# Whole padded rows as one run of 406 columns in the products of two 3x3 convolutions

## The chip, the cores and the metric

The kernel is one program on the 8 NeuronCores of one Trainium2 chip, four cores to a die. The time is the device time of the slowest core, in microseconds (us).

## The reference

x is (32, 64, 56, 56) in f32 and goes through four layers. The change lies in the first:

```python
w1b, w2b = sign(w1), sign(w2)                         # 3x3, 64 -> 64 channels, padding 1
out = relu(_batchnorm(_conv3x3(x, w1b), gamma1, beta1))
out = _batchnorm(_conv3x3(out, w2b), gamma2, beta2)   # mean and variance over images and pixels
x = relu(out + x)
```

The second layer is a state-space scan (Mamba) over 4 groups of 16 channels, the third a grouped bottleneck of 1x1, 3x3 and 1x1 convolutions with a residual, the fourth four directional scans with a kernel 9 wide along rows and columns. All is f32.

## The kernel before

The mean and variance of the batch norms run over all 32 images, so every core computes both convolutions for all of them (`ALL` = 32), and keeps its own 4 images (`N`) for the later layers. The work has stages, separated by barriers over the engines: convolution 1 (`conv_pe(pe, sa, 0)`), convolution 2 (`conv_pe(pe, sbm, 1)`), the scan with the third layer and a part of the fourth, then the rest of the fourth.

An image lies as pairs of rows: the 128 partitions are 64 channels times two rows (odd and even), and 28 (`HALF`) pairs of 56 pixels. With its padding it is 29 rows of 58 elements (`xpad`). A 3x3 convolution in this layout takes three kx and two row offsets `ab`: six products with a 128x128 weight of signs. Each input is split in a high fp32r part and a low remainder (`xparts[:, b, part]`), so a result takes 12 matmuls that accumulate in one PSUM bank. An image is cut in four quarters (`QT`) of seven rows (`QR`), `QN` = 392 results; `ps` has eight banks, and buffer b = n % 2 takes four of them. In all 32 x 4 x 12 x 2 = 3072 matmuls, at line L262. Each is preceded by its own load of weights.

VectorE (`convs_dve`) splits the next image ahead of quarter 0 (`split_high`, L281, a cast) and of quarter 2 (`split_low`, L286, a subtraction), and after the 12 products of a quarter copies the bank to `yout` (L303) and takes its statistics (L304, `bn_stats`), which frees the bank (`psum_free`). In convolution 1 every image is copied, and ScalarE's queue stores it to memory (L1084); in convolution 2 only the core's own four are. The first image of each convolution is split in four pieces of rows (`FIRST_ROWS`, `split_first`, L271 and L273), so that the products can begin early; SyncE loads these pieces in convolution 1 (L910), and ScalarE makes them from `yout` by the norm and relu in convolution 2 (L1111). The signs of the weights are made by ScalarE at L1080. `keep_warm` (L239) issues bf16 matmuls on a tile of zeros ahead of a stage.

Outside these two stages, the names that follow are used: `spread_du` (L602) multiplies `stack` (fp32r, 448 contiguous elements) by a 128x128 selection, L446 is a plain f32 product of 448 contiguous elements, L847 and L863 are product and addition of a step of the fourth layer, L755 a copy out of PSUM.

Of the kernel before, what the change touches and what calls it, by code (L numbers as in the profile page):

```python
# [73 lines left out]
def build(nc, x_pairs, x_own, pack_a, pack_c, pack_r, pack_d, pack_s, out):  # L74
# [3 lines left out]
    QT = 4  # L78
    QR = HALF // QT
    QN = QR * W  # L80
    T = 448
    TR = T // W
    KT = HW // T
# [12 lines left out]
    with ExitStack() as ctx:  # L96
        def sem(name):
            return ctx.enter_context(nc.semaphore(name))
# [34 lines left out]
        with ExitStack() as m:  # L133
            wa = sb(m, "wa", [P, na])
            signs = sb(m, "signs", [P, 2, 6, P], F32R)
            xpad = sb(m, "xpad", [P, 2, HALF + 1, W + 2])
            xparts = sb(m, "xparts", [P, 2, 2, HALF + 1, W + 2], F32R)
            yin = sb(m, "yin", [P, 2, PIX])
            yout = sb(m, "yout", [P, 2, PIX])
            stats = sb(m, "stats", [P, ALL * QT, 6])  # L140
# [51 lines left out]
            "dbu_done", "scan_done", "prod_done", "y_summed", "y_gated", "out_mm", "out_evac", "mix_mm", "mix_copied",  # L192
            "mixed", "bias_step", "bias_ready", "conv_done", "conv_evac", "edged")}
        first_in = [sem(f"a_first_in{q}") for q in range(QT)]
        conv1_in, warm_ready = sem("conv1_in"), sem("warm_ready")
        ln_loaded = [sem("c_ln_loaded0"), sem("c_ln_loaded1")]
        spread_in = [sem(f"c_spread_in{i}") for i in range(UN)]

# [40 lines left out]
                pe.matmul(ps[:, bank, 0:256], warm[:, 0:P], warm[:, 0:256], start=True, stop=True)  # L239


        FIRST_ROWS = [(q * QR + min(q, 1), (q + 1) * QR + 1) for q in range(QT)]

        def splits(n):

# [2 lines left out]
        def conv_pe(pe, s, layer):  # L248
            pe.wait_ge(s["weights_ready"], 1)
            for n in range(ALL):  # L250
                b = n % 2
                pe.wait_ge(s["split"], splits(n) if n else 1)
                for q in range(QT):
                    if n == 0 and q:
                        pe.wait_ge(s["split"], q + 1)

                    if n >= 2:
                        pe.wait_ge(s["psum_free"], (n - 2) * QT + q + 1)
                    for kx in range(3):
                        for ab in range(2):  # L260
                            for part in range(2):
                                mm = pe.matmul(ps[:, b * QT + q, 0:QN], signs[:, layer, kx * 2 + ab, :],  # L262
                                               xparts[:, b, part, q * QR + ab:q * QR + ab + QR, kx:kx + W],
                                               start=(kx + ab + part == 0), stop=(kx + ab + part == 4))
                    mm.then_inc(s["conv_done"], 1)

        def split_first(v, s, ready):
            for q, (first, end) in enumerate(FIRST_ROWS):
                v.wait_ge(*ready(q))
                high, low, src = (*(xparts[:, 0, part, first:end, :] for part in range(2)), xpad[:, 0, first:end, :])  # L270
                v.tensor_copy(high, src).then_inc(s["high"], 1)  # L271
                v.wait_ge(s["high"], q + 1)
                v.tensor_tensor(low, src, high.bitcast(F32), ALU.subtract).then_inc(s["split"], 1)  # L273

        def split_high(v, s, n, ready):
            b = n % 2
            v.wait_ge(*ready(n))

            if n >= 2:
                v.wait_ge(s["conv_done"], (n - 1) * QT)  # L280
            v.tensor_copy(xparts[:, b, 0, :, :], xpad[:, b, :, :]).then_inc(s["high"], 1)  # L281

        def split_low(v, s, n):
            b = n % 2
            v.wait_ge(s["high"], splits(n))
            v.tensor_tensor(xparts[:, b, 1, :, :], xpad[:, b, :, :], xparts[:, b, 0, :, :].bitcast(F32), ALU.subtract)\  # L286
                .then_inc(s["split"], 1)

        def convs_dve(v, s, ready, copied, free):

            for n in range(ALL):
                b = n % 2
                for q in range(QT):
                    if q == 0 and n + 1 < ALL:
                        split_high(v, s, n + 1, ready)
                    if q == 2 and n + 1 < ALL:
                        split_low(v, s, n + 1)
                    v.wait_ge(s["conv_done"], n * QT + q + 1)
                    if copied(n):

                        if q == 0 and free(n):
                            v.wait_ge(s[f"stored{b}"], free(n))
                        v.tensor_copy(yout[:, b, q * QN:(q + 1) * QN], ps[:, b * QT + q, 0:QN]).then_inc(s["out_ready"], 1)  # L303
                    v.bn_stats(stats[:, n * QT + q, :], ps[:, b * QT + q, 0:QN]).then_inc(s["psum_free"], 1)  # L304

        def batch_stats(v, s, g0, scale, shift):
            n = [0]
# [679 lines left out]
        def _(pe):  # L987
            pe.wait_ge(warm_ready, 1)
            keep_warm(pe, 7, WARM_A)
            conv_pe(pe, sa, 0)  # L990

            pe.wait_ge(sa["psum_free"], (ALL - 1) * QT)
# [200 lines left out]
        @block.vector  # L1193
        def _(v):
            v.memset(warm[:, :], 0.0).then_inc(warm_ready, 1)
            split_first(v, sa, lambda q: (first_in[q], 16))
            convs_dve(v, sa, lambda n: (sa[f"in_loaded{n % 2}"], (n + 1) // 2 * 16),
                      lambda n: True, lambda n: n // 2 * 16)
            batch_stats(v, sa, 0, SCALE1, SHIFT1)
            barrier(v, 1)  # L1200
            split_first(v, sbm, lambda q: (sbm["padded"], (q + 1) * 2))

            v.wait_ge(pack_c_in, 32)
            for s in range(2):
                for k in range(4):
                    v.tensor_tensor(wtap[:, s, k, :], wrs("conv_in", s, P), wrs("taps", k, P), ALU.mult)
            v.tensor_copy(seld[:, :, :], wrs("select_d").rearrange("p (b m) -> p b m", m=P))
            v.wait_ge(S["wdt_mm"], 1)
            v.tensor_copy(wdt[:, :], ps[:, 7, 0:P]).then_inc(S["ready"], 1)
            convs_dve(v, sbm, lambda n: (sbm["padded"], splits(n) * 2), kept, lambda n: 32 if n >= 4 else 0)  # L1210
            batch_stats(v, sbm, 2, SCALE2, SHIFT2)
            barrier(v, 2)

            ln_sum(v, 0)
            mix_copy(v)
            ln_sum(v, 1)

            v.memset(xn[:, :, 0:3], 0.0)
            v.memset(xpad3[:, :, 0:H + 2:H + 1, :], 0.0)
            v.memset(xpad3[lo, :, 1:H + 1, 0:1], 0.0)  # L1220
            v.memset(xpad3[hi, :, 1:H + 1, HALF:HALF + 1], 0.0).then_inc(S["ready"], 1)
            mix_place(v)

            v.wait_ge(S["mixed"], 1)
            log_over(v, 0)
            log_neg(v, 0)
            v.memset(ps[:, DU_BANK:DU_BANK + 4, 1:2], 0.0)
            v.memset(ps[:, DU_BANK:DU_BANK + 4, T + 2:T + 3], 0.0)
            low_part(v, 0)
            mix_bias(v)  # L1230
            ln_sum(v, 2)
            for j in range(LEAD["drive"]):
                drive(v, 0, j)
            log_over(v, 1)
            log_neg(v, 1)
            for tile in range(TILES):
                for j in range(UN):
                    n, i = later(tile, j + LEAD["drive"])
                    if n < TILES:
                        drive(v, n, i)  # L1240
                    scan(v, tile, j)
                    for name in DVE_AT.get(j, ()):
                        if name == "gate":
                            if tile:
                                gate(v, tile - 1)
                        elif name == "low":
                            if tile + 1 < TILES:
                                low_part(v, tile + 1)
                        elif name == "ln_sum":
                            if tile in STARTED:  # L1250
                                ln_sum(v, STARTED[tile])
                        elif name == "edges":
                            if tile > CONV_LAG and (tile - CONV_LAG) % N == 0:
                                correct_edges(v, (tile - CONV_LAG) // N - 1)
                        elif name.startswith("row"):
                            m = step_in(tile, int(name[3:]))
                            if m:
                                scan_add(v, 0, m)
                        elif tile + 2 < TILES:
                            (log_over if name == "over" else log_neg)(v, tile + 2)  # L1260
            scan_add(v, 0, EARLY + 1)
            gate(v, TILES - 1)
            for m in range(EARLY + 2, EARLY + LATE + 1):
                scan_add(v, 0, m)
            correct_edges(v, KT - 1)
            ended(v)
            for d, m in WALK[EARLY + LATE:]:
                scan_add(v, d, m)
# [172 lines left out]
```

## Time and profile before

| | |
|---|---|
| median of 3 runs | 1726.55 us (1726.22 to 1727.43) |
| the profiled execution, device time | 1727.4 us |
| its span on the slowest core | 1725.6 us (cores 1720.0 to 1725.6 us) |
| mean granted TensorE clock of the cores | 0.966 to 0.971 of full |
| TensorE busy, share of the span | 1527.9 us, 89% |
| weight loads busy | 1136.2 us, 66% |
| VectorE busy | 1238.7 us, 72% |
| ScalarE, GpSimd busy | 751.6 us, 533.2 us |
| HBM traffic over the span | 117 GB/s |

The profile records one execution on every core; the span is the time from the first to the last instruction of a core. PE is TensorE's matmuls, PEld its weight loads, which overlap them, DVE is VectorE, ACT ScalarE. Matmuls are pipelined: a matmul's duration is longer than the distance to the start of the next one. The stages of the two convolutions reach from 7.8 to about 293 us and from 305.7 to about 589 us.

### The profile page before, as it was taken

To read this page: it belongs to the slowest core of one execution; us is meant where nothing else is said; L and a number is where in the kernel's file an instruction comes from. 1 tells how busy PE (TensorE), PEld (TensorE's weight loads), DVE (VectorE), ACT (ScalarE), POOL (GpSimd) and SP (SyncE) were. 2 spreads that over 40 slices of the span, in tenths; PEclk is the share of its full clock that TensorE was granted. 3 is DMA by queue.
4 is the path that set the end of the run, shared out by engine and by line. 5 is a ranking of instruction groups with operands and counts; after the bars stand their busy time and mean duration, and the time that the engine had idled before them with its cause. 6 is when DMAs were issued, how large, how long until landed. Compare 5 with 4: busy or idle time off the path is not lost.

```text
span 1725.6 us, 22430 instructions; the slowest of 8 cores (1720.0 to 1725.6 us)
## 1 busy us (share of the span) xinstructions
PE 1527.9 (89%) x8114; PEld 1136.2 (66%) x8114; DVE 1238.7 (72%) x1878; ACT 751.6 (44%) x1316; POOL 533.2 (31%) x302
## 2 busy tenths in 40 slices
PE   8999998999999978887888888988888788888887
PEld 8999998999999833333444444444444366666666
DVE  6777777765555459999999999999999951111111
ACT  0000000543333176866777676767777423322111
POOL 0000000000000037676666766667766630000000
PEclk9999999999999998898999999999999999999999
DMA  6755553362222056767666576756758500000000
GB/s 196 251 192 184 184 185 125 81 162 94 94 93 97 1 133 162 186 150 181 176 150 185 141 184 160 185 153 164 180 139 201 165 1 1 1 1 1 12 33 33
DMA packets 113887, 216.40 MB, mean 125 GB/s; under 512 B 27888, under 2 KB 100464, under 8 KB 113776
## 3 DMA queue, kind: packets, MB, share of 16 engines
q1 hardware_dynamic: 108880, 188.41, 41.0%
q10 hardware_dynamic: 4896, 26.56, 3.9%
q8 instruction: 64, 1.05, 0.3%
q14 instruction: 47, 0.39, 0.1%
HBM read 165.13 MB, written 36.93 MB: 117 GB/s over the span
## 4 chain that ended last, share of the span: by engine, by line
PE 51%; DVE 25%; issue 21%; ACT 1%; DMA 1%; SPq 0%; DVEq 0%; PEldq 0%; POOL 0%; PEld 0%; ACTq 0%; POOLq 0%
PE ps L262 33%; PE ps L847 14%; DVE ps L615 13%; DVE pv L863 4%; DVE da L629 2%; DVE ds L544 1%; DVE ds L538 1%; DVE parts L567 1%; PE ps L649 1%; PE ps L432 1%; DVE yg L657 1%; PE ps L602 1%; PE ps L700 1%; DVE R L726 0%; DVE bn L316 0%
## 5 line engine op out<-in xcount | busy, mean ns | idle before, releaser
L262 PE MATMUL ps<-xparts,signs 128*128 128x392 f32 x3072 | 569.0, 347 | 3.6 <-ACT signs L1080 3.6
L262 PEld LDWEIGHTS ps<-xparts,signs 128*128 128x128 f32 x3072 | 568.1, 189 | 4.4 <-ACT signs L1080 4.1
L638 POOL TENSOR_TENSOR room<-da,bsp 128x896 f32<-128x896 f32 x224 | 449.6, 2007 | 230.0 <-DVE da L629 189.9
L629 DVE TENSOR_TENSOR_SCAN da<-da,ps 128x449 f32<-128x449 f32 (+1 forms) x448 | 480.3, 1072 | 0.0
L602 PE MATMUL ps<-stack,seld 128*128 128x448 f32 x448 | 231.4, 521 | 121.8 <-DVE da L629 111.5
L602 PEld LDWEIGHTS ps<-stack,seld 128*128 128x128 f32 x448 | 87.5, 196 | 343.2 <-DVE da L629 297.5
L615 DVE TENSOR_TENSOR ps<-ps,bsp 128x448 f32<-128x448 f32 x448 | 272.2, 608 | 5.2 <-PE ps L602 5.0
L607 ACT ACTIVATE da<-da,nega 128x448 f32<-128x448 f32 x448 | 272.1, 662 | 2.8 <-DMA da<-delta_copy 2.1
L847 PE MATMUL ps<-pv,early 128*128 128x112 f32 x1650 | 225.8, 282 | 51.6 <-DVE pv L863 51.0
L847 PEld LDWEIGHTS ps<-pv,early 128*128 128x128 f32 x1650 | 196.6, 191 | 95.8 <-DVE pv L863 94.9
L863 DVE SCALAR_TENSOR_TENSOR pv<-ps,R 128x112 f32<-128x112 f32 x220 | 67.9, 309 | 263.1 <-PE ps L847 263.1
L304 DVE BATCH_NORM_STATS2 stats<-ps 128x6 f32<-128x392 f32 x256 | 145.1, 567 | 107.1 <-PE ps L262 107.1
L1278 POOL MEMSET stack<- 64x3584 f32 x1 | 3.1, 3084 | 597.6 <-PEq L175 597.6
L1111 ACT ACTIVATE xpad<-yin,bn 64x1568 f32<-64x1568 f32 x60 | 102.2, 1703 | 151.1 <-DVE xparts L286 123.5
L303 DVE COPY yout<-ps 128x392 f32<-128x392 f32 x144 | 81.3, 565 | 74.4 <-PE ps L262 73.6
L649 PE MATMUL ps<-room,wc 128*32 128x448 f32 x896 | 127.2, 623 | 0.9 <-POOL room L638 0.9
L286 DVE TENSOR_TENSOR xparts<-xpad,xparts 128x1682 fp32r<-128x1682 f32 x62 | 117.4, 1894 | 0.0
L1092 ACT ACTIVATE nega<-wc 128x16 f32<-128x16 f32 x1 | 0.2, 216 | 262.6 <-DVE yout L303 262.6
L432 PE MATMUL ps<-xn,wtap 128*128 128x448 f32 x224 | 107.7, 589 | 0.2 <-ACT xn L526 0.2
L700 PE MATMUL ps<-xpad,lw 128*128 128x224 f32 (+2 forms) x336 | 81.8, 370 | 0.0
L847 PEld LDWEIGHTS ps<-pv,ws_down 128*128 128x128 f32 x550 | 68.9, 195 | 14.0 <-issue 8.8
L847 PE MATMUL ps<-pv,ws_down 128*128 128x112 f32 x550 | 72.7, 279 | 2.5 <-DVE pv L863 2.5
(121 smaller groups left out, 1212.4 us busy)
## 6 DMA issues: line engine op xcount, KB each, us to landing
da<-delta_copy SPq DMA_DIRECT2D x448, 224.0 KB, 5.2
xpad<-in_x_pairs SPq DMA_DIRECT2D x31, 841.0 KB, 4.7
y_pairs<-yout ACTq DMA_DIRECT2D x30, 784.0 KB, 4.6
yin<-y_pairs SPq DMA_DIRECT2D x30, 784.0 KB, 4.3
stack<-parts SPq DMA_DIRECT2D x224, 56.0 KB, 3.8
delta_copy<-dlt SPq DMA_DIRECT2D x28, 224.0 KB, 2.0
y_nchw<-yout SPq DMA_DIRECT2D x8, 392.0 KB, 5.5
early<-in_x_own SPq DMA_DIRECT2D x14, 224.0 KB, 5.9
```

The lines of the kernel that those rows point to most:

```text
L262: mm = pe.matmul(ps[:, b * QT + q, 0:QN], signs[:, layer, kx * 2 + ab, :], xparts[:, b, part, q * QR + ab:q * QR + ab + QR, kx:kx + W], st ...
L286: v.tensor_tensor(xparts[:, b, 1, :, :], xpad[:, b, :, :], xparts[:, b, 0, :, :].bitcast(F32), ALU.subtract)\
L304: v.bn_stats(stats[:, n * QT + q, :], ps[:, b * QT + q, 0:QN]).then_inc(s["psum_free"], 1)
L432: mm = pe.matmul(tmp_bank(("u", tile)), wtap[:, i % 2, k, :], span(xn[:, i // 2], kt % 2 * T + k, T, kt % 2), start=(k == 0), stop=(k == 3))
L602: pe.matmul(drives(j % 4), seld[:, j // GR, :], stack[:, n % 2, j % GR, :], start=True, stop=True).then_inc(S["du_spread"], 1)
L607: a.activation(elements(j, 1, n), elements(j, 1, n), ACT.Exp, scale=nega[:, j:j + 1])\
L615: v.tensor_tensor(du, du, bsp[:, n % 2, 0, :], ALU.mult).then_inc(S["dbu_done"], 1)
L629: v.tensor_tensor_scan(a, a, d, start, ALU.mult, ALU.add).then_inc(S["scan_done"], 1)
L638: g.tensor_tensor(prod[:, j % 8:j % 8 + 2, :], elements(j, 2, n), bsp[:, n % 2, 1:2, :].to_broadcast([P, 2, T]), ALU.mult).then_inc(S["pro ...
L649: mm = pe.matmul(ps[DI * grp:DI * (grp + 1), Y_BANK, 0:T], wcs("reduce_n", b, DI), prod[:, (b * GR + grp) % 8, :], start=False, stop=(b == 3))
L847: mm = pe.matmul(scan_bank(m), scan_weights(d, s), pv[:, (m - 1) % 4, :, s:s + HALF], start=(s == 0), stop=(s == KS - 1))
L863: v.scalar_tensor_tensor(line(m), scan_bank(m).rearrange("p (n j) -> p n j", j=HALF), 0.0, current(d, position(d, m)), ALU.max, ALU.add).t ...
```

## The change

Each matmul of the two convolutions reads one contiguous run of `QX` = 7 x 58 = 406 elements, which begins at row `q * QR + ab` and column `kx`, instead of seven rows of 56 at a pitch of 58, and writes 406 columns of its bank. The two columns at the end of each row are products across a row's end; they are not read: `conv_rows` views the bank as seven rows of 58 and takes 56 of each. The last run of an image reaches two elements beyond its padded rows, so `xparts` gets two more elements per part, which VectorE sets to zero once and for which TensorE waits (`slack_zeroed`). The first quarter's products now touch nine rows, not eight, so `FIRST_ROWS` gives 0-9, 9-16, 16-23, 23-29 for 0-8, 8-15, 15-22, 22-29.

```diff
+    XW = W + 2
+    QX = QR * XW
+    XN = (HALF + 1) * XW
...
-            xparts = sb(m, "xparts", [P, 2, 2, HALF + 1, W + 2], F32R)
+            xparts = sb(m, "xparts", [P, 2, 2, XN + 2], F32R)
...
-        FIRST_ROWS = [(q * QR + min(q, 1), (q + 1) * QR + 1) for q in range(QT)]
+        FIRST_ROWS = [(q * QR + 2 * min(q, 1), min((q + 1) * QR + 2, HALF + 1)) for q in range(QT)]
...
-                                mm = pe.matmul(ps[:, b * QT + q, 0:QN], signs[:, layer, kx * 2 + ab, :],
-                                               xparts[:, b, part, q * QR + ab:q * QR + ab + QR, kx:kx + W],
+                                at = (q * QR + ab) * XW + kx
+                                mm = pe.matmul(ps[:, b * QT + q, 0:QX], signs[:, layer, kx * 2 + ab, :],
+                                               xparts[:, b, part, at:at + QX],
                                                start=(kx + ab + part == 0), stop=(kx + ab + part == 4))
...
+        def padded_rows(n, part, first=0, end=HALF + 1):
+            return xparts[:, n % 2, part, first * XW:end * XW].rearrange("p (r w) -> p r w", w=XW)
+
+        def conv_rows(n, q):
+
+            return ps[:, n % 2 * QT + q, 0:QX].rearrange("p (r w) -> p r w", w=XW)[:, :, 0:W]
...
-            v.tensor_copy(xparts[:, b, 0, :, :], xpad[:, b, :, :]).then_inc(s["high"], 1)
+            v.tensor_copy(padded_rows(n, 0), xpad[:, b, :, :]).then_inc(s["high"], 1)
...
-            v.tensor_tensor(xparts[:, b, 1, :, :], xpad[:, b, :, :], xparts[:, b, 0, :, :].bitcast(F32), ALU.subtract)\
+            v.tensor_tensor(padded_rows(n, 1), xpad[:, b, :, :], padded_rows(n, 0).bitcast(F32), ALU.subtract)\
...
-                        v.tensor_copy(yout[:, b, q * QN:(q + 1) * QN], ps[:, b * QT + q, 0:QN]).then_inc(s["out_ready"], 1)
-                    v.bn_stats(stats[:, n * QT + q, :], ps[:, b * QT + q, 0:QN]).then_inc(s["psum_free"], 1)
+                        v.tensor_copy(yout[:, b, q * QN:(q + 1) * QN].rearrange("p (r w) -> p r w", w=W), conv_rows(n, q))\
+                            .then_inc(s["out_ready"], 1)
+                    v.bn_stats(stats[:, n * QT + q, :], conv_rows(n, q)).then_inc(s["psum_free"], 1)
...
             keep_warm(pe, 7, WARM_A)
+            pe.wait_ge(slack_zeroed, 1)
             conv_pe(pe, sa, 0)
...
             v.memset(warm[:, :], 0.0).then_inc(warm_ready, 1)
+            v.memset(xparts[:, :, :, XN:XN + 2].bitcast(F32), 0.0).then_inc(slack_zeroed, 1)
```

## Rows read from the trace of the kernel before

**Rows 1.** The page: span, chain by line, and the convolutions' groups

```profile
span 1725.6 us, 22430 instructions; the slowest of 8 cores (1720.0 to 1725.6 us)
...
PE ps L262 33%; PE ps L847 14%; DVE ps L615 13%; DVE pv L863 4%; DVE da L629 2%; DVE ds L544 1%; DVE ds L538 1%; DVE parts L567 1%; PE ps L649 1%; PE ps L432 1%; DVE yg L657 1%; PE ps L602 1%; PE ps L700 1%; DVE R L726 0%; DVE bn L316 0%
...
L262 PE MATMUL ps<-xparts,signs 128*128 128x392 f32 x3072 | 569.0, 347 | 3.6 <-ACT signs L1080 3.6
L262 PEld LDWEIGHTS ps<-xparts,signs 128*128 128x128 f32 x3072 | 568.1, 189 | 4.4 <-ACT signs L1080 4.1
```

**Rows 2.** The chain in order of time: start us, us, what

```profile
7.84 285.45 PE ps L262 x1536
...
306.02 283.18 PE ps L262 x1536
```

**Rows 3.** Windows: us, busy (xcount) PE, PEld, DVE, ACT, POOL, PEclk, DMA, GB/s

```profile
25.00:290.00 265.00, 265.00 (x1442) 264.90 (x1441) 204.18 (x299) 0.43 (x2) 0.00 (x0) 1.00 0.55 196
320.00:580.00 260.00, 260.00 (x1415) 259.90 (x1414) 153.75 (x193) 95.35 (x56) 0.00 (x0) 1.00 0.33 100
```

**Rows 4.** Tile xparts, 50 to 290 us: duration ns min/median/max, starts

```profile
L262 PE MATMUL ps<-xparts,signs x1306: 341/346/352, 49.7 to 290.0; 128*128 128x392 f32 x187
```

**Rows 5.** Line L262, 8.4:12.9 and 305.7:306.7 us, and the window 300.2:306.7

```profile
L262 PE MATMUL ps<-xparts,signs x15: 528/528/695, 7.8 to 12.6; 128*128 128x392 f32 x15
L262 PEld LDWEIGHTS ps<-xparts,signs x14: 330/330/330, 8.3 to 12.6; 128*128 128x128 f32 x14
...
L262 PE MATMUL ps<-xparts,signs x3: 512/528/675, 305.7 to 306.5; 128*128 128x392 f32 x3
...
300.20:306.70 6.50, 5.13 (x23) 3.95 (x24) 3.70 (x12) 4.99 (x7) 0.00 (x0) 0.50 0.00 0
```

**Rows 6.** A product of L446: in the timeline (start us, us), and its durations

```profile
669.13 0.92 PE L446 MATMUL ps<-u,wdt 128*128 128x448 f32 x2
...
L446 PE MATMUL ps<-u,wdt x2: 539/539/539, 669.1 to 669.5; 128*128 128x448 f32 x2
```

**Rows 7.** Timeline of core 3, three windows: first two of four, third, fourth

```profile
628.56 0.65 PE L602 MATMUL ps<-stack,seld 128*128 128x448 f32 x2 [3.28 <-DMA stack<-parts]
...
629.04 0.37 PE L602 MATMUL ps<-stack,seld 128*128 128x448 f32 x1
...
629.25 0.36 PE L602 MATMUL ps<-stack,seld 128*128 128x448 f32 x1
```

**Rows 8.** Line L602, first four matmuls, on core 0 and core 5

```profile
L602 PE MATMUL ps<-stack,seld x4: 362/366/443, 627.2 to 627.9; 128*128 128x448 f32 x4
...
L602 PE MATMUL ps<-stack,seld x4: 363/368/446, 630.2 to 630.9; 128*128 128x448 f32 x4
```

**Rows 9.** Timeline: the weight loads of one step of L847

```profile
1403.13 1.19 PEld L847 LDWEIGHTS ps<-pv,ws_down 128*128 128x128 f32 x10 [0.73 <-issue]
```

**Rows 10.** Timeline: the first piece's split in both layers, and what follows

```profile
3.60 0.40 DVE L271 CAST xparts<-xpad 128x464 fp32r<-128x464 f32 x1 [2.59 <-DMA xpad<-in_x_pairs]
4.04 0.64 DVE L273 TENSOR_TENSOR xparts<-xpad,xparts 128x464 fp32r<-128x464 f32 x1
6.94 0.84 ACT L1080 ACTIVATE signs<-wa 128x768 fp32r<-128x768 f32 x1 [4.92 <-DMA wa<-in_pack_a]
...
303.58 0.64 DVE L273 TENSOR_TENSOR xparts<-xpad,xparts 128x464 fp32r<-128x464 f32 x1
...
305.67 2.60 PE L262 MATMUL ps<-xparts,signs 128*128 128x392 f32 x10
```

**Rows 11.** Groups of VectorE over the whole span: busy us, mean ns | idle before

```profile
L304 DVE BATCH_NORM_STATS2 stats<-ps 128x6 f32<-128x392 f32 x256 | 145.1, 567 | 107.1 <-PE ps L262 107.1
...
L303 DVE COPY yout<-ps 128x392 f32<-128x392 f32 x144 | 81.3, 565 | 74.4 <-PE ps L262 73.6 <-DMA y_pairs<-yout 0.9
L863 DVE SCALAR_TENSOR_TENSOR pv<-ps,R 128x112 f32<-128x112 f32 x220 | 67.9, 309 | 263.1 <-PE ps L847 263.1
...
L755 DVE COPY room<-ps 128x325 f32<-128x325 f32 x1 | 0.5, 488 | 0.0
```

More of the change, by code:

```diff
@@ L194, in build @@
         first_in = [sem(f"a_first_in{q}") for q in range(QT)]
-        conv1_in, warm_ready = sem("conv1_in"), sem("warm_ready")
+        conv1_in, warm_ready, slack_zeroed = sem("conv1_in"), sem("warm_ready"), sem("slack_zeroed")
         ln_loaded = [sem("c_ln_loaded0"), sem("c_ln_loaded1")]
@@ L269, in split_first @@
                 v.wait_ge(*ready(q))
-                high, low, src = (*(xparts[:, 0, part, first:end, :] for part in range(2)), xpad[:, 0, first:end, :])
+                high, low, src = (*(padded_rows(0, part, first, end) for part in range(2)), xpad[:, 0, first:end, :])
                 v.tensor_copy(high, src).then_inc(s["high"], 1)
```

## The prediction

> **What bounds the kernel now.** I began with the page [rows 1]: the 3072 matmuls of L262, the products of both 3x3 convolutions, keep TensorE busy for 569.0 of 1725.6 us, and the chain that ended last spends 33% of the span on them. The reader is to see that no other group of that size lies on the chain. The chain in order of time [rows 2] puts them in two unbroken pieces, x1536 from 7.84 us and x1536 from 306.02 us. The windows in the middle of those pieces [rows 3] show TensorE busy all the time at a granted clock of 1.00. They give the spacing: 1442 + 1415 = 2857 matmuls touch 525 us, and one lasts 346 ns [rows 4], so (525.0 + 2 x 0.346) / 2857 = 184.0 ns from start to start. Every nanosecond of that spacing is worth 3.07 us of span, because no wait in these stretches hides it. VectorE and the DMA have room there (204.18 of 265 us busy; DMA share 0.55).
>
> So the question is only what the spacing is made of. 392 columns at 2.4 GHz are 163.3 ns; 20.7 ns are left, and the rows have to say whether they belong to the seven pieces, to the columns, or to the matmul.
>
> **The rows that divide the 20.7 ns.** Four comparisons.
>
> First, the clock. In the first microseconds the weight loads of the same matmul start 0.33 us apart (x14 from 8.3 to 12.6, 4.3 / 13), and 392 / 1.2 GHz is 0.327 us. That this is the lower clock shows in the matmuls' 528 ns: the second layer's first three have it too, in a stretch with a granted clock of 0.50 [rows 5]. At 1.2 GHz the seven pieces cost nothing. The extra exists only at 2.4 GHz, so it is something that feeds the array and keeps up with half speed.
>
> Second, the other type. The plain f32 product of 448 columns in one run is two instructions of 539 ns that together take 0.92 us, so 0.38 us apart, where 2 x 448 columns at 2.4 GHz are 373.3 ns [rows 6]. With a type that takes twice as long for a column there is no extra to speak of. I set 1.6 ns as the fixed cost of a matmul, an estimate within that rounding; with 0 in its place the sum below moves by half a microsecond. The fp32r matmul at full clock is the special case.
>
> Third, and this decides: the trace has fp32r matmuls with one contiguous run of 448 columns, back to back and at full clock. The first four drives of the scan stage (L602, core 3) start at 628.56, ..., 629.04 and 629.25 us. The first two end at 628.56 + 0.65 = 629.21, the third at 629.41 and the fourth at 629.61 [rows 7]. Starts are 0.21 us apart and ends 0.20. On six cores the four stand back to back. Their durations are 362 to 368 ns in all but the first [rows 8], which show the first and the fifth of the six; less the 346 - 184 = 162 ns by which a duration exceeds the spacing, this is 200 to 206. I take 203.5 ns. 448 columns at 2.4 GHz are 186.7 ns: a contiguous run is also 16.8 ns late. So most of the extra does not belong to the pieces.
>
> Fourth, the weight loads. Their busy row is as full as the matmuls' (264.90 of 265 us) at 189 ns each [rows 1, 3], which looks like a bound. But ten f32 loads of the same 128x128 size fit into 1.19 us beside the short matmuls of L847 [rows 9], (1.19 - 0.19) / 9 = 111 ns apart. They wait for the matmuls here, not the other way round.
>
> **The change part by part.**
>
> *The products (conv_pe).* No matmul is added or removed. Each goes from 392 columns in seven pieces to 406 in one. With a rate r per column, 1.6 ns per matmul and p per piece, the two fp32r spacings are 448 r + 1.6 + p = 203.5 and 392 r + 1.6 + 7 p = 184.0. These give p = 0.94 ns and r = 0.4486 ns. Then 406 r + 1.6 + p = 184.7 ns: the fourteen pad columns cost 6.3 ns, the six pieces fewer give back 5.6, and +0.7 ns x 3072 = **+2.1 us** remains. The bounds of this term: if all that is late in the contiguous row belongs to the matmul and nothing to the column, 406 / 2.4 + 16.8 = 186.0 ns, +2.0 ns, +6.1 us. If the contiguous spacing is really 202 ns, the low reading of row and median, the same two equations give p = 1.2, r = 0.445 and 183.3 ns, -2.1 us.
>
> The Trainium skill (TensorE: Matmul & The Clock Gate, Back-to-back issue gap) gives N / 2.4 + 2.5 ns for a warm matmul, whatever the shape of what it reads. By it the 392 columns would take 165.8 ns where this trace has 184.0, so trace and page differ and the trace decides; and the change would add 5.8 ns a matmul, which is the second rival below.
>
> *The cold matmuls.* Some 16 + 3 run at 1.2 GHz. There 14 columns cost 11.7 ns: **+0.2 us**, at most.
>
> *The first image (FIRST_ROWS, the memset of the two slack columns).* The first piece has 9 rows for 8, 522 elements for 464. Cast and subtraction of 464 elements take 0.40 and 0.64 us, so 58 more are at most 0.05 + 0.08 us [rows 10]. In layer 1 this and a memset of eight elements lie ahead of the signs, which end at 7.78 us, while the split was over at 4.68. In layer 2 the first split ends at 304.22 and TensorE takes up its first product at 305.67, after its keep-warm matmuls, so 1.4 us cover it. Nothing; without the cover 0.1 to 0.3 us. The pieces after it begin and end a row later, and TensorE has twelve half-speed matmuls (3.9 us) on a piece ahead of the next. The first DMA is one row longer on the same queue; it lands before 3.60 us, against the signs' weights at 6.94.
>
> *The readers of PSUM (convs_dve).* The copy and the statistics still take 392 elements, now as seven rows of 56 at a pitch of 58. No row shows these two so. An image of 48 matmuls lasts 8.83 us, and VectorE is busy for 204.18 / 265 of it, 6.8 us [rows 3]. The nearest rows: the addition of L863 takes 309 ns for 112 elements in four pieces, and the contiguous PSUM copies of 392 and 325 elements (565 and 488 ns [rows 11], 1.15 ns an element) continue to 243 ns for 112. So four pieces cost at most 0.07 us and seven 0.12, on eight reads 0.9 us an image: 7.7 us, still below 8.83. Bounds: nothing, and 0.12 us on each of the two reads at the end of each layer, which are on the path (0.5 us in all). I take **0**.
>
> *The split writes* stay contiguous. The part stride moves from 1682 to 1684 elements, and casts and subtractions keep their counts.
>
> Sum: 2.1 + 0.2 = +2.3 us. The profiled execution took 1727.4 us with a span of 1725.6; the median of the runs is 1726.55, 0.85 below it. 1726.55 + 2.3 = **1728.8 us**.
>
> **The rivals.**
>
> *The pieces own the extra.* If the contiguous row of L602 is late for a cause of its own (few in a row, with ACT and DMA at work beside it) and a sustained run isn't, all of 184.0 - 163.3 - 1.6 = 19.1 ns belongs to seven pieces, 2.7 each. Then 406 columns take 169.2 + 1.6 + 2.7 = 173.5 ns: -10.5 ns x 3072 = -32 us, 1694 us. For it speaks that cold matmuls and plain f32, with time to spare, hide the pieces; against it the same 362 to 368 ns on six cores, the fourth in line as late as the second [rows 7, 8]. Half of it would be 1711 us.
>
> *The columns are paid and nothing comes back.* If the extra is no matter of pieces (a cost of each matmul, or of each line of memory read, of which a run of 406 touches as many as seven of 56), 14 / 2.4 = 5.8 ns are added: 189.8 ns, +17.9 + 0.2 us, 1744.7 us. This is the rival on the slower side; it decides once six pieces give back less than 5 ns of their 5.6. For it speaks that the spacing is 184.0 in both layers and that a contiguous run is late too; against it that 448 columns would then be 207.4 ns, the top of what was read. The Trainium skill (SBUF — State Buffer, Door 1: The DMA port swizzle) says that each access that crosses to a new 16-byte line pays: seven rows of 56 f32 touch 101 to 105 lines and one run of 406 touches 102, which would leave the extra where it is; no row here shows it by itself.
>
> *VectorE becomes the bound.* It has 8.83 - 6.8 = 2.0 us an image to spare, 0.25 us on each of eight PSUM reads. If the pitch makes a read slower by more than that (45%), the first layer slows: at double, 8 x 0.56 + 6.8 = 11.3 us for 8.83, some 30 images, +74 us, 1801 us. Nothing in the rows comes near it.
>
> **How the numbers follow.** Chances: the forecast 0.60 (its own range 1724.5 to 1733), the pieces own it, in whole or in good part, 0.21, columns paid in full 0.15, VectorE 0.04. A difference within 0.2% (3.45 us) is about what a measurement of this kernel can't tell from none. The forecast's case puts most of its chance there, but its upper bound of +6.3 lies outside: of its 0.60, 0.05 faster, 0.36 same, 0.19 slower. So faster 0.26, same 0.36, slower 0.38. The range goes up to include the full price of the columns, 1746, and down to 1703, more than half of the pieces' rival, which leaves out some 0.1 below and 0.05 above.
>
> **What the changed profile would show.** L262 with x3072, one run of 406; in the middle of a layer some 1436 matmuls in the first window of [rows 3] where 1442 were, and a duration near 347 ns. About 336 ns and 1530 matmuls say that the pieces owned the extra, 352 ns and 1398 that the columns were paid in full. The copy and the statistics within 0.12 us of their 565 and 567 ns [rows 11], with the wait for PE ahead of them as before. A wait of L262 for VectorE would make me wrong by the third rival. The prediction fails if four matmuls in a row don't stand for fifteen hundred.

## The result and the profile after

The changed kernel is slower by 0.25%: its ratio to the kernel before is 1.0025 (95% interval 1.0015 to 1.0034), +4.3 us on 1726.6 us. The forecast was +2.3 us. The profiled execution took 1729.82 us with a span of 1728.0 us. Comparisons here leave out the executions in which one die showed a lower granted clock; of one version below that left two (1719.3 and 1720.5 us), so it is given without a ratio.

The page of the changed kernel, the lines that answer to [rows 1] and [rows 11]; L266 is the matmul that was L262, L316 and L314 are the statistics and the copy:

```profile
span 1728.0 us, 22431 instructions; the slowest of 8 cores (1723.9 to 1728.0 us)
...
L266 PE MATMUL ps<-xparts,signs 128*128 128x406 f32 x3072 | 572.9, 349 | 4.0 <-ACT signs L1093 4.0
L266 PEld LDWEIGHTS ps<-xparts,signs 128*128 128x128 f32 x3072 | 571.6, 189 | 5.2 <-issue 4.4
...
L316 DVE BATCH_NORM_STATS2 stats<-ps 128x6 f32<-128x392 f32 x256 | 145.1, 567 | 109.2 <-PE ps L266 109.2
...
L314 DVE COPY yout<-ps 128x392 f32<-128x392 f32 x144 | 81.3, 565 | 76.3 <-PE ps L266 75.3
```

The group is 3.9 us busier than in [rows 1]. The readers of PSUM kept their 567 and 565 ns: a pitch of 58 costs them nothing. The chain in order of time (start us, us, what) answers to [rows 2]:

```profile
8.20 287.10 PE ps L266 x1536
...
308.23 285.51 PE ps L266 x1536
```

The pieces grew by 1.7 and 2.3 us, 4.0 together, which is the whole of the difference within its interval. The mean over the eight cores, from the first start to the last end of a layer's matmuls, grew by 2.2 us in each layer, 4.4 together, and what lies between and behind the two layers changed by less than 0.5 us. The windows of [rows 3]:

```profile
25.00:290.00 265.00, 265.00 (x1431) 264.70 (x1430) 203.16 (x297) 0.43 (x2) 0.00 (x0) 1.00 0.55 195
320.00:580.00 260.00, 260.00 (x1403) 259.71 (x1402) 151.76 (x191) 96.28 (x57) 0.00 (x0) 1.00 0.34 100
```

TensorE is never idle here, at the same granted clock, and 1431 matmuls fit where 1442 did. (525.0 + 2 x 0.348) / 2834 = 185.5 ns. From the first and the last start of an unbroken stream of some 1460 matmuls, the spacing is 184.10 ns before and 185.49 after, on every core and in both layers. So +1.39 ns x 3072 = +4.3 us: the time went into the spacing. The first piece's split took 0.43 + 0.70 us for 0.40 + 0.64, under the same cover as before:

```profile
3.83 0.43 DVE L282 CAST xparts<-xpad 128x522 fp32r<-128x522 f32 x1 [2.81 <-DMA xpad<-in_x_pairs]
4.30 0.70 DVE L284 TENSOR_TENSOR xparts<-xpad,xparts 128x522 fp32r<-128x522 f32 x1
7.26 0.84 ACT L1093 ACTIVATE signs<-wa 128x768 fp32r<-128x768 f32 x1 [5.24 <-DMA wa<-in_pack_a]
...
305.92 0.70 DVE L284 TENSOR_TENSOR xparts<-xpad,xparts 128x522 fp32r<-128x522 f32 x1
...
307.88 1.36 PE L266 MATMUL ps<-xparts,signs 128*128 128x406 f32 x3
```

### The profile page after: what moved, and what is told of

Same layout as the page of the kernel before. It is cut to its first block, busy times and chain, and to the rows that moved or that the text cites. A ratio compares the mean times of both kernels' runs of the same rounds, so it can differ in the third digit from the quotient of the medians.

```text
span 1728.0 us, 22431 instructions; the slowest of 8 cores (1723.9 to 1728.0 us)
## 1 busy us (share of the span) xinstructions
PE 1532.5 (89%) x8114; PEld 1137.2 (66%) x8114; DVE 1238.6 (72%) x1879; ACT 752.4 (44%) x1316; POOL 533.3 (31%) x302
## 4 chain that ended last, share of the span: by engine, by line
PE 50%; DVE 25%; issue 22%; ACT 1%; DMA 0%; DVEq 0%; PEldq 0%; PEld 0%; POOL 0%; SPq 0%; ACTq 0%; POOLq 0%
PE ps L266 33%; PE ps L859 14%; DVE ps L627 14%; DVE pv L875 4%; DVE da L641 2%; DVE ds L556 1%; DVE parts L579 1%; DVE ds L550 1%; DVE yg L669 1%; PE ps L444 1%; DVE R L738 0%; PE ps L712 0%; PE ps L661 0%; DVE bn L328 0%; DVE early L512 0%
## 5 line engine op out<-in xcount | busy, mean ns | idle before, releaser
L266 PE MATMUL ps<-xparts,signs 128*128 128x406 f32 x3072 | 572.9, 349 | 4.0 <-ACT signs L1093 4.0
L266 PEld LDWEIGHTS ps<-xparts,signs 128*128 128x128 f32 x3072 | 571.6, 189 | 5.2 <-issue 4.4
L316 DVE BATCH_NORM_STATS2 stats<-ps 128x6 f32<-128x392 f32 x256 | 145.1, 567 | 109.2 <-PE ps L266 109.2
L314 DVE COPY yout<-ps 128x392 f32<-128x392 f32 x144 | 81.3, 565 | 76.3 <-PE ps L266 75.3
```

Source lines behind the costliest of these rows:

```text
L266: mm = pe.matmul(ps[:, b * QT + q, 0:QX], signs[:, layer, kx * 2 + ab, :], xparts[:, b, part, at:at + QX], start=(kx + ab + part == 0), st ...
L316: v.bn_stats(stats[:, n * QT + q, :], conv_rows(n, q)).then_inc(s["psum_free"], 1)
```

## Experiments

What stood open was why +1.39 ns and not +0.7, and whether a price per piece is the mechanism at all. The theory was rate, fixed cost and price per piece; the rivals were columns alone, the lines of memory, the weight load beside the matmul, the work of the array, and the width of the data. In some of the runs the results are not those of the convolution, as the text on each says; they measure the spacing alone. Nearly all experiments are read from one number, the spacing. Each fence shows the window 320 to 530 us (or 25 to 265) of core 5 with the columns of [rows 3]; the spacing is (stretch + one duration) / count, to some 0.15 ns, and the second decimal comes from the starts in the stream. The two kernels compared, before (x1143) and after (x1134), first 210.346 / 1143 = 184.0 and then 185.5 ns:

```profile
320.00:530.00 210.00, 210.00 (x1143) 209.92 (x1142) 126.02 (x160) 81.70 (x48) 0.00 (x0) 1.00 0.37 107
```

```profile
320.00:530.00 210.00, 210.00 (x1134) 209.77 (x1133) 124.60 (x158) 80.04 (x48) 0.00 (x0) 1.00 0.37 109
```

**Fewer and more columns in one run.**

```diff
-    ps[:, b * QT + q, 0:QX], ... xparts[:, b, part, at:at + QX]
+    ps[:, b * QT + q, 0:QC], ... xparts[:, b, part, at:at + QC]    # QC = 392, 448 or 504
```

> The changed kernel with runs of 392 columns in place of 406, from the same start addresses; the results are therefore not those of the convolution (each row is cut short and shifted), and the copy and the statistics read 392 contiguous elements. Theory (per column, per matmul and per piece, fitted to 448 contiguous 203.5 ns, 406 contiguous 185.5 ns and 392 in seven pieces 184.1 ns): 0.43 ns a column, some 11 ns a matmul, 0.8 ns a piece, so the spacing falls to 179.5 ns, 3072 x -6.0 ns = -18 us against the changed kernel, -14 us against the kernel before. The prediction's own constants say 178.4 ns. Rival, the pieces cost nothing and 392 columns are 392 columns: 184.1 ns, the time of the kernel before.

> The changed kernel with runs of 504 columns of which only the first 406 are used; the first image's pieces get one row more and the slack 98 elements more. Theory: 11.5 + 504 x 0.43 = 227.5 to 228.5 ns a matmul, +131 us against the changed kernel. Rival, all that is late in a contiguous run belongs to the matmul: 504 / 2.4 + 16.3 = 226.3 ns. Rival, all of it belongs to the column: 504 x 185.5 / 406 = 230.3 ns. A fit through 392, 406 and 504 gives rate and fixed cost to 0.1 ns.

> The changed kernel with contiguous runs of 448 columns, of which the first 406 are used. It asks whether the four matmuls of the scan stage, read as 203.5 ns for the prediction, stood for a sustained stream. The line through the runs of 392 and 504 gives 179.17 + 56 x 0.4433 = 204.0 ns. If a sustained stream were slower than four in a row, 205 ns or more; if the reading of the rows was off, anything else.

The run of 392, in 320 to 530 us:

```profile
320.00:530.00 210.00, 210.00 (x1174) 210.00 (x1173) 128.14 (x162) 85.01 (x50) 0.00 (x0) 1.00 0.37 112
```

The run of 504 and then that of 448, in 25 to 265 us:

```profile
25.00:265.00 240.00, 240.00 (x1050) 197.49 (x1049) 149.66 (x220) 0.00 (x0) 0.00 (x0) 1.00 0.45 161
```

```profile
25.00:265.00 240.00, 240.00 (x1185) 222.41 (x1184) 168.55 (x248) 0.00 (x0) 0.00 (x0) 1.00 0.51 184
```

392 columns take 179.17 ns, 448 take 202.83 and 504 take 228.82. The run of 392 gave 1711.3 us (one run, 1724.7 beside it), as the theory had it. So unbroken columns are cheaper than the seven pieces by 4.93 ns, and the change gives exactly this back; the fourteen columns then cost 185.49 - 179.17 = 6.32 ns. The 448 settle the prediction's main reading: four matmuls in the scan stage were read as 203.5 ns, a sustained stream takes 202.83. In the 504 the weight loads are busy for 197.49 us beside 240.00 of matmuls: they follow the matmuls and don't bound them. The line isn't straight: 0.42 ns a column from 392 to 448, 0.46 from 448 to 504. The rival in which all of a run's lateness belongs to the matmul missed 504 by 2.5 ns, that of the column by 1.5; through 392 and 504 goes 0.443 ns a column and 5.4 ns a matmul. But 406 and 448, which are nearer to this change, fit the first of these rivals: over their columns at 2.4 GHz the runs of 392, 406 and 448 take 15.8, 16.3 and 16.2 ns, nearly the same for each matmul, and only 504 takes 18.8.

**Other numbers of pieces within the same 406 elements.**

```diff
-    xparts[:, b, part, at:at + QX]
+    xparts[:, b, part, at:at + QX].rearrange("p (r w) -> p r w", w=29)[:, :, 0:28]     # fourteen
+    xparts[:, b, part, at:at + QX].rearrange("p (r w) -> p r w", w=203)[:, :, 0:196]   # or two
```

> 392 columns in fourteen pieces of 28 at a pitch of 29, from the same start addresses and within the same 406 elements; the results are not those of the convolution. Theory, each further piece costs 0.8 to 0.9 ns: 184.1 + 7 x 0.8 = 190 ns (the prediction's 0.94: 190.6). Rival, the extra follows the 16-byte lines that are touched: about 109 lines for 103, 185.3 ns. Rival, pieces cost nothing: 184.1 ns.

> 392 columns in two pieces of 196 at a pitch of 203, within the same 406 elements; the results are not those of the convolution. Theory: one further piece on the run of 392, 179.5 + 0.8 = 180.3 ns. Rival, the first break costs most of it (something that only a broken run loses): close to 184 ns.

Fourteen pieces, then two:

```profile
320.00:530.00 210.00, 210.00 (x1142) 209.95 (x1141) 124.49 (x159) 81.32 (x48) 0.00 (x0) 1.00 0.36 108
```

```profile
320.00:530.00 210.00, 210.00 (x1164) 209.98 (x1163) 127.45 (x162) 82.47 (x49) 0.00 (x0) 1.00 0.36 108
```

Here my theory fell. Fourteen pieces cost 184.10 ns, to the hundredth what seven cost, not 190. Two cost 180.83. No price per piece gives 1.66 ns for one break, 4.93 for six and 4.93 for thirteen. The rival of 16-byte lines expected 185.3, because it counted a line again for each piece that touches it; the fourteen pieces skip single elements and touch no more lines than the run of 406. What orders the numbers is how far the reading spans. From first to last element, 392 columns in one run span 392 (179.17 ns), in two pieces 399 (180.83), in seven 404 (184.10), in fourteen 405 (184.10); the run of 406 takes 185.49.

**Rows at a pitch of 57.** The right pad of a row and the left pad of the next are both zero, so one will do.

```diff
-    XW = W + 2
-    QX = QR * XW
+    XW = W + 1
+    QX = QR * XW - 1          # 398; the input is laid out at this pitch too
```

> The changed kernel with rows at a pitch of 57: the right pad of a row is the left pad of the next, so a quarter is one run of 7 x 57 - 1 = 398 columns, and a padded image has 1653 elements instead of 1682 (the input is laid out so). It computes the whole reference. Theory: 185.5 - 8 x 0.43 = 182.0 ns a matmul, 3072 x -2.1 ns = -6.4 us against the kernel before (1720.2 us, ratio 0.9963) and -10.7 us against the changed one. Rival, an odd row length or odd part sizes make VectorE's cast slower (1.02 us to twice that): still within its 2 us of room, so the same time. Rival, six pieces fewer are worth nothing: 184.1 + 6 / 2.4 = 186.6 ns, +7.7 us.

The second version reads the same layout in seven pieces again, `[:, :, 0:W]` of rows of 57:

> Rows at a pitch of 57 as in the first version, but read again as seven pieces of 56 (392 columns), so that each break skips one element. It computes the whole reference. The runs so far: 392 columns take 179.17 ns unbroken, 180.83 with one break that skips seven elements, 184.10 with six breaks that skip two, and 184.10 with thirteen that skip one. Theory, the price of a break hangs on what it skips and on how it cuts the reading, some 0.4 ns for one element: 179.2 + 6 x 0.38 = 181.5 ns, 0.8 ns less than the 398 columns in one run, 1716.6 us. Rival, six breaks cost what six breaks cost at a pitch of 58: 184.1 ns, the time of the kernel before. Rival, the span of addresses counts (392 + 6 = 398): 182.2 ns.

One run of 398, then seven pieces in a span of 398:

```profile
320.00:530.00 210.00, 210.00 (x1155) 209.94 (x1154) 125.41 (x161) 81.72 (x49) 0.00 (x0) 1.00 0.36 108
```

```profile
320.00:530.00 210.00, 210.00 (x1156) 210.00 (x1155) 125.30 (x160) 81.99 (x49) 0.00 (x0) 1.00 0.36 108
```

182.22 and 182.01 ns. The number of pieces, six columns more or fewer, hardly matters; the span does, as the second version's last rival said. One pair is out of order, though: two pieces span 399 and take 1.4 ns less than the run of 398. A count of the groups of four elements (16 bytes) that a matmul touches, each counted once, sets this right. It is worked out from the start addresses in the kernels, on the assumption that the tile begins at a whole group, and averaged over the starts:

| reading | span | groups | spacing, ns | less 4 / 2.4 ns a group |
|---|---|---|---|---|
| run of 392 | 392 | 98.7 | 179.17 | 14.7 |
| two pieces | 399 | 99.5 | 180.83 | 15.0 |
| pitch 57, run of 398 | 398 | 100.25 | 182.22 | 15.1 |
| pitch 57, seven pieces | 398 | 100.25 | 182.01 | 14.9 |
| seven pieces, before | 404 | 101.7 | 184.10 | 14.7 |
| fourteen pieces | 405 | 102.0 | 184.10 | 14.1 |
| run of 406, after | 406 | 102.2 | 185.49 | 15.2 |
| run of 448 | 448 | 112.7 | 202.83 | 15.1 |
| run of 504 | 504 | 126.7 | 228.82 | 17.7 |

The seven elements that the two pieces skip always hold one whole group, which isn't read; a skip of one or two elements holds none, so its elements are paid like the rest. No run was made to test this count, and it leaves about a nanosecond between the readings and more at 504.

The first version computes the whole reference with the same parts and is, beside the second, the fastest that does: ratio to the kernel before 0.9956 (0.9942 to 0.9970), 1719.0 us. Its spacing explains (184.10 - 182.22) x 3072 = 5.8 of the 7.6 us; the rest is within the interval. The second took 1719.3 and 1720.5 us, the same within what two runs can tell.

**Where a run starts, the weight load, and the work of the array.** Three edits of the changed kernel, one each:

```diff
-    at = (q * QR + ab) * XW + kx
+    at = (q * QR + ab) * XW // 4 * 4
```

> The changed kernel with every run of 406 moved down to a start that is a multiple of four elements, the same for all three kx; the results are not those of the convolution. Theory, the spacing of a contiguous run doesn't hang on where in a 16-byte line it starts: 185.5 ns, within 0.5. Rival, a start off the line costs a further line or two, one to two cycles on three quarters of the runs: 184 to 184.8 ns.

```diff
-    pe.matmul(ps[:, b * QT + q, 0:QX], signs[:, layer, kx * 2 + ab, :],
+    pe.matmul(ps[0:32, b * QT + q, 0:QX], signs[:, layer, kx * 2 + ab, 0:32],
...
+    v.memset(ps[:, :, :], 0.0).then_inc(slack_zeroed, 1)       # once, at the start
```

> The changed kernel with weights of 32 columns in place of 128, so a quarter of the results is computed and the rest of the banks holds zeros. The moving run stays 406 columns. Theory, the matmul's own reading sets the spacing: 185.5 ns as before. Rival, the weight load that reads beside it takes time from it: with a quarter of the load the extra of 16 ns falls to 4 to 8 ns, 173 to 178 ns.

```diff
-    ACT.Sign).then_inc(s["weights_ready"], 1)
+    ACT.Copy, scale=0.0).then_inc(s["weights_ready"], 1)
```

> The changed kernel with all weights zero, so the products are zero and the outputs wrong. Theory, the spacing doesn't depend on data: 185.5 ns. Rival, the array is slowed by its load of work (a limiter that the granted clock doesn't show): 171 to 173 ns with nothing toggling behind the weights.

In that order:

```profile
320.00:530.00 210.00, 210.00 (x1138) 209.82 (x1137) 125.56 (x159) 81.58 (x48) 0.00 (x0) 1.00 0.36 108
```

```profile
320.00:530.00 210.00, 210.00 (x1142) 123.50 (x1141) 124.68 (x159) 81.75 (x48) 0.00 (x0) 1.00 0.36 108
```

```profile
320.00:530.00 210.00, 210.00 (x1134) 209.77 (x1133) 125.10 (x159) 81.52 (x48) 0.00 (x0) 1.00 0.35 107
```

Starts on a multiple of four elements take 184.80 ns, 0.69 less: a start inside a group of four costs something, as the rival had it, but about a nanosecond on the two thirds of the runs that start so, not the extra of 16 ns. With a quarter of the weight columns the load busies its row for 123.50 of 210 us and the spacing is 184.10, 1.39 less. So the shorter load gives back a twelfth of the extra, and not half or more as its rival had it; the run also writes a quarter of the results, and the two aren't told apart. With zero weights the spacing is 185.49: the weights' values and the array's work on them have no part in it.

**Two bytes a column.**

```diff
-    signs = sb(m, "signs", [P, 2, 6, P], F32R)
+    signs = sb(m, "signs", [P, 2, 6, P], BF16)        # and xparts likewise
...
```

> The changed kernel with signs and both parts in bf16 in place of fp32r (high part and remainder together keep some 16 bits of the input, so the convolutions are less exact). Same 406 columns in one run. Theory, the extra comes from feeding four bytes a column at the full clock: it vanishes with two bytes, 406 / 2.4 + 2.5 = 171.7 ns. Rival, it belongs to addresses and runs whatever the width: near 185.5 ns.

> The kernel before with signs and both parts in bf16 (less exact, as above), 392 columns in seven pieces of 56. Theory, pieces cost only where the feed has nothing to spare: 392 / 2.4 + 2.5 = 165.8 ns, 3072 x -18.3 ns = -56 us, about 1670 us; and the run of 406 would lose 5.9 ns against it. Rival, a piece costs 0.8 ns for any type: 171 ns, -40 us, 1687 us.

The duration lines of L266 (run of 406) and then L262 (seven pieces) in 320 to 530 us of core 5, and of the latter's page the group with its idle time:

```profile
L266 PE MATMUL ps<-xparts,signs x1222: 332/335/338, 319.8 to 529.9; 128*128 128x406 bf16 x175
```

```profile
L262 PE MATMUL ps<-xparts,signs x1252: 327/329/336, 319.8 to 529.9; 128*128 128x392 bf16 x179
```

```profile
L262 PE MATMUL ps<-xparts,signs 128*128 128x392 bf16 x3072 | 521.7, 332 | 8.8 <-DVE xparts L286 6.1
```

With bf16 the run of 406 takes 172.1 ns, 2.9 above its columns at 2.4 GHz: 13 of the extra 16 ns are gone (1689.3 us, one run). The weight loads are shorter too (118.46 of 210 us), but they are about as short in the run with 32 weight columns (123.50), which keeps the extra. So it goes with the four-byte type at the full clock. That it is the reading of four bytes a column, and not the arithmetic of fp32r, is argued from the count of groups and not shown: bf16 changes both. The seven pieces take 167.9 ns, 4.6 above theirs, between theory and rival: in the starts, the four matmuls with kx = 1 stand some 172 ns apart and the others some 165.9. In bf16 the change of this study would cost 4 ns a matmul. The seven-piece kernel ran at a ratio of 0.9753 (0.9734 to 0.9772) to the kernel before, 1683.4 us: 16.2 ns x 3072 = 50 us of spacing, of which some 7 came back as waits for data, the 8.8 us of idle time above in place of 3.6 among them. It keeps fewer bits of the inputs.

## Why the prediction was right, and where it was off

*What bounds.* Right: both stages are a stream of matmuls and every nanosecond of spacing arrives in the time. 1.39 ns x 3072 is the measured difference.

*The four comparisons.* The clock, the type and the contiguous run were read rightly, and the weight loads nearly: 448 in a row measured 202.83 ns for 203.5, bf16 lost most of the extra, and a shorter load changed 1.4 ns.

*The term of the products.* This is the one that was mis-sized. It had +6.3 ns for the fourteen columns and -5.6 ns for six pieces; measured are +6.32 and -4.93. The difference of two nearly equal terms doubled from 0.7 to 1.39 ns, +2.1 to +4.3 us, and carried the result just past 0.2%. The cause of the size lies in the step before, "1.6 ns per matmul and p per piece". From 392 to 448 columns an fp32r matmul takes about 16 ns beside its columns at 2.4 GHz, ten times the 1.6 that the prediction took from plain f32, so r = 0.4486 was too high, and there is no p. The prediction inferred a price per piece from two spacings that differ in pieces and in columns at once; fourteen pieces refute it. Its value of 0.94 ns worked only because six pieces and twelve skipped elements went together here. That the sum came near is in part luck: the same two equations with the measured 202.83 and 184.10 ns give 184.07 for the run of 406, no change at all, so the reading of the four matmuls, 0.7 ns too high, moved the forecast towards the result. The bounds of the term, -2.1 to +6.1 us, held, and the upper one had the better mechanism: all the lateness to the matmul, with 16.2 ns from the measured 448, gives 185.3 ns.

*The pieces own the extra.* Refuted: the run of 392 still takes 179.17 ns, 15.8 above its columns.

*The columns are paid and nothing comes back.* Refuted in its price, 189.8 ns; its 207.4 ns for 448 columns lay above the 206 that was read, and 202.83 was measured. Its ground, that lines of memory count and a run of 406 spans as many as seven of 56, was closer to what was found than my forecast's. But I drew the wrong sum from it. If the span sets the spacing, the kernel before had paid for its pads already, and only the two elements beyond its last piece are new. They, or the half group more in the table, are worth 0.8 ns at 2.4 GHz; 0.6 of the measured 1.39 ns stays unexplained. The prediction also counted 101 to 105 lines for seven pieces; that counts a line again for each piece that touches it, and each line once it is 101 or 102, with 102 or 103 for the run of 406.

The Trainium skill (SBUF — State Buffer, Door 1: The DMA port swizzle) says that each access that crosses to a new 16-byte line pays. The spacings agree with this as far as they follow the groups of four in the table, 98.7 groups at 179.17 ns and 102.2 at 185.49.

*VectorE, the first image, the cold matmuls.* The zeros held: 565 and 567 ns, a cover of 1.3 us and more at both starts. The cold matmuls stand some 339 ns apart for some 327 before, the 12 ns of the forecast; the 0.2 us that they were to add couldn't be told apart in the time.

Open is what makes 0.51 ns a column from 392 to 398, 0.41 to 406 and to 448, and 0.46 to 504, why fourteen pieces take no more than seven, and whether the groups of four are the cause or only go with it. Widths that differ by single columns weren't tried.

## What to carry to other kernels

Before trading pieces for columns, find one spacing that varies only the pieces and one that varies only the columns; a price per piece that is inferred from both at once is a guess. For fp32r matmuls at full clock, elements that are skipped by ones and twos are paid like those that are read, so such padding is worth removing from the layout, not from the access pattern. The one longer skip tried, of seven elements, cost less than its span; still longer ones weren't tried. And where two terms of opposite sign nearly cancel, the sign is decided by errors that each term would hide.

## What the runs showed of the hardware

An fp32r matmul of contiguous columns at full clock takes 179.17 ns for 392, 182.22 for 398, 185.49 for 406, 202.83 for 448 and 228.82 for 504, 15.8 to 18.8 ns over columns / 2.4 GHz; bf16 takes 172.1 for 406. At 1.2 GHz the fp32r spacing shows no such extra: some 339 ns for 406 columns, which are 338 at that clock. The spacing of the two kernels compared is the same to 0.01 ns on all cores and in both layers, and with zero weights. Seven bf16 pieces of 56 columns with kx = 1, the only one with an odd first element, cost about 6 ns a matmul more than with kx = 0 or 2; that the odd start is the cause wasn't tested.
